# A vision-transformer layer on one core: rooms for the weight bounds, and the attention stage as a pipeline over image pairs

### What does this kernel compute?

```
h = concatenate(cls_tok, tokens(x))                    # 8 x 257 x 192
u = layernorm(h)
K = real(sum_n C*Bbar*exp(dA*l))                       # 192 x 257
h = h + irfft(rfft(u, 2L) * rfft(K, 2L))[:, :L]
x = layernorm(h)
logits = x @ w_gate                                    # 192 x 8
top_p, top_i = top_k(softmax(logits), 2); top_p /= sum(top_p)
o_k = gelu(x @ w_fc[:, :, top_i[k]]) @ w_proj[:, :, top_i[k]]
h = h + sum_k top_p[k] * o_k
```

### What does the change do?

1. Weight bounds: seven rooms in place of four buffers; seven pieces are searched by VectorE (one load for each of five rooms, two later ones in others), eleven are summed by ScalarE through two rooms. The transform matrices are loaded after the weights. ScalarE's list of work for the tokens is in another order.
2. The scales are computed before the first norms in VectorE's list.
3. Each transform of a pair is two frequency halves with a signal each. VectorE multiplies and adds each half; GpSimd adds none. Transforms, inverse transforms, transposes and logits of different pairs alternate in TensorE's list.
4. The second norm is on ScalarE (scale and bias), and so in front of its weight pieces.
5. Logits: the gate matrix, padded with zeros to 32 columns, is the stationary operand; four tiles give four strips of 32 partitions, which are copied and transposed back. The last positions are summed in four strips too, and the strips added by one more matmul.
6. One reciprocal square root on GpSimd for a pair's four tiles, where there were two.

```diff
+SEARCHED = [2, 3, 4, 5, 6, 16, 17]
+SUMMED = [n for n in range(2 * STAT_PIECES) if n not in SEARCHED]
...
+        STAT_ROOMS = (stage[:, 0, :], stage[:, 1, :], hroom[:, 0:WC], inv[:, :, :].rearrange("p k n -> p (k n)"),
+                      fwd[:, :, :].rearrange("p k n -> p (k n)"), uroom[:, WC:2 * WC], uroom[:, 2 * WC:3 * WC])
...
+            stat_load(0)
+            stat_load(1)
...
+            for n in range(2, 7):
+                stat_load(n)
...
+            for n in SUMMED[2:]:
+                sp.wait_ge(wsum_taken, SUMMED.index(n) - 1)
+                stat_load(n)
+            for n in SEARCHED[5:]:
+                sp.wait_ge(wmax_taken, SEARCHED.index(n) - 1)
+                stat_load(n)
             sp.dma_start(fwd[:, :, :], t["fwd"]).then_inc(four_in, 16)
             sp.dma_start(inv[:, :, :], t["inv"]).then_inc(four_in, 16)
...
-            for c in range(B // 2):
-                pool.wait_ge(prod_ready, c + 1)
-                pr = prod[:, c % 2].rearrange("p k (f n) -> p k f n", f=2)
-                for part, op in ((0, ALU.subtract), (1, ALU.add)):
-                    dst = yhat[:, 2 * part:2 * part + 2, 2 * c:2 * c + 2, :].rearrange("p f b d -> p f (b d)")
-                    last = nc.gpsimd.tensor_tensor(dst, pr[:, 2 * part], pr[:, 2 * part + 1], op)
-                last.then_inc(yhat_ready, 1)
...
+            def second_norm(c):
+                act.wait_ge(norm_ready, c + 1)
+                if c == 0:
+                    act.wait_ge(piece_low, 5)
+                for lt in range(2):
+                    for b in (2 * c, 2 * c + 1):
+                        j = 8 * lt + b
+                        nc.scalar.activation(xg[:, j, :], h[:, lt, b], ACT.Identity, scale=rstd[:, j:j + 1],
+                                             bias=nmr[:, j:j + 1]).then_inc(x_ready, 1)
+                x_high(c)
...
             act.wait_ge(scale_ready, 1)
-            high_parts(*range(9))
+            high_parts(*range(6))
+            for c in range(B // 2):
+                second_norm(c)
+                if c == 3:
+                    act.wait_ge(parts_ps, 1)
+                    nc.scalar.activation(last_parts[:, :], ps[:, 0, 0:D], ACT.Copy).then_inc(parts_sb, 1)
+                x_turned(c)
+                strips(c)
+                if c < 3:
+                    high_parts(*((6, 7, 8), (9, 10, 11), (12, 13, 14))[c])
...
+            def products(c, f):
+                n = 2 * c + f
+                dve.wait_ge(uhat_ps, n + 1)
+                re, im = (ps[:, 2 * f + k, 0:2 * D].rearrange("p (b d) -> p b d", b=2) for k in range(2))
+                kr, ki = (bc(khat[:, 2 * k + f], 1, 2) for k in range(2))
+                yr, yi = (yhat[:, 2 * k + f, 2 * c:2 * c + 2, :] for k in range(2))
+                own.inc(v.tensor_tensor(yr, re, kr, ALU.mult))
+                own.inc(v.tensor_tensor(cross[:, f, 0], im, ki, ALU.mult))
+                own.inc(v.tensor_tensor(yi, re, ki, ALU.mult))
+                v.tensor_tensor(cross[:, f, 1], im, kr, ALU.mult).then_inc(prod_ready, 1)
+                own.sync()
+                v.tensor_tensor(yr, yr, cross[:, f, 0], ALU.subtract).then_inc(yhat_ready, 1)
+                dve.wait_ge(prod_ready, n + 1)
+                v.tensor_tensor(yi, yi, cross[:, f, 1], ALU.add).then_inc(yhat_ready, 1)
...
+            scales()
+            first_norm(0)
+            first_norm(1)
+            dve.wait_ge(khat_ready, 1)
+            products(0, 0)
+            first_norm(2)
+            products(0, 1)
+            first_norm(3)
+            products(1, 0)
+            products(1, 1)
+            dve.wait_ge(scale_ready, 1)
+            low_parts(0, 1)
+            first_norm_last()
+            second_stats(0)
+            products(2, 0)
+            low_parts(2, 3, 4)
+            second_root(0)
+            products(2, 1)
+            second_stats(1)
+            products(3, 0)
+            second_root(1)
+            products(3, 1)
+            pair_logits(0)
+            low_parts(5, 6)
+            second_stats(2)
+            second_root(2, meanwhile=lambda: low_parts(7))
+            pair_logits(1)
+            low_parts(8)
+            second_stats(3)
+            second_root(3, meanwhile=lambda: low_parts(9))
+            last_positions()
+            low_parts(10)
+            pair_logits(2)
+            low_parts(11)
...
+            def logit_strips(c):
+                pe.wait_ge(xt_sb, c + 1)
+                for k, (w, rows) in enumerate(((wga, P), (wgb, D2))):
+                    for m in range(4):
+                        ins = mm(ps[TA * m:TA * m + TA, 6, 0:P], lhsT=w[:, :], rhs=xt[0:rows, k, m * P:(m + 1) * P],
+                                 start=k == 0, stop=k == 1)
+                ins.then_inc(strip_ps, 1)
...
+            transform(0)
+            transform(1)
+            pe.wait_ge(h_sb, 9)
+            pe.wait_ge(u00_ready, 1)
+            inverse(0)
+            transform(2)
+            inverse(1)
+            turn_x(0)
+            transform(3)
+            logit_strips(0)
+            inverse(2)
+            logits_back(0)
+            turn_x(1)
+            inverse(3)
+            logit_strips(1)
+            last_positions()
+            logits_back(1)
+            turn_x(2)
+            logit_strips(2)
+            pe.wait_ge(parts_sb, 1)
+            mm(ps[0:B, 1, 0:D], lhsT=C["strips"], rhs=last_parts[:, :], start=True, stop=True).then_inc(ylast_ps, 1)
+            logits_back(2)
+            turn_x(3)
+            logit_strips(3)
+            logits_back(3)
```

More of the change, by code:

```diff
@@ L121, in shape_constants @@
     put("regroup", where[:, None] == np.arange(P)[None, :])
+    put("strips", (p % TA)[:, None] == np.arange(B)[None, :])
     put("row0", (p == 0)[:, None] * np.ones((1, B)))
@@ L203, in vit_layer @@
         last_col = sb("last_col", [P, B, B])
-        wga = sb("wga", [P, NE])
-        wgb = sb("wgb", [D2, NE])
+        wga = sb("wga", [P, TA])
+        wgb = sb("wgb", [D2, TA])
+        last_parts = sb("last_parts", [P, D])
+        nmr = sb("nmr", [P, TILES])
         khat = sb("khat", [P, KT, D])
@@ L307, in vit_layer @@
         prod_at = at
-        prod, at = view(sroom, at, [P, 2, KT, 4 * D])
+        at += TILES * XW
+        cross, at = view(sroom, at, [P, 2, 2, 2, D])
+        xt, at = view(sroom, at, [P, 2, 4 * P])
+        xt_last, at = view(sroom, at, [P, 2, B])
+        lgt, at = view(sroom, at, [P, P])
+        assert at <= prod_at + 6144
+        at = prod_at + 6144
         xg_flat = sroom[:, at:at + 3 * WC]
@@ L347, in vit_layer, with stat_room, stat_loads @@
         o_sb = xg[:, 0:O_RING, :]
-        def stat_buffer(n):
-            return stage[:, n % 4, :] if n % 4 < 2 else uroom[:, (n % 4 - 1) * WC:(n % 4) * WC]
+        STAT_ROOMS = (stage[:, 0, :], stage[:, 1, :], hroom[:, 0:WC], inv[:, :, :].rearrange("p k n -> p (k n)"),
+                      fwd[:, :, :].rearrange("p k n -> p (k n)"), uroom[:, WC:2 * WC], uroom[:, 2 * WC:3 * WC])
+        def stat_room(n):
+            if n in SUMMED:
+                return SUMMED.index(n) % 2
+            k = SEARCHED.index(n)
+            return 2 + k if k < 5 else k
+        def stat_loads(n):
+            return 16 * sum(stat_room(m) == stat_room(n) for m in range(n + 1))
         def piece_buffer(n):
@@ L391, in vit_layer @@
         wsum_taken = sem("wsum_taken")
-        rates_in, logd_in = sem("rates_in"), sem("logd_in")
-        stat_in = [sem(f"stat_in{i}") for i in range(4)]
+        rates_in, logd_in, fk_in = sem("rates_in"), sem("logd_in"), sem("fk_in")
+        stat_in = [sem(f"stat_in{i}") for i in range(7)]
         piece_in = [sem(f"piece_in{i}") for i in range(8)]
@@ L440, in vit_layer, with root_tiles @@
         veps_ready, rstd_ready = sem("veps_ready"), sem("rstd_ready")
-        PAIR_ROOTS, LAST_ROOT = [(P, ((2 * c, 2 * c + 2), (8 + 2 * c, 10 + 2 * c))) for c in range(B // 2)], (B, ((16, 17),))
-        ROOTS = PAIR_ROOTS + [LAST_ROOT] + PAIR_ROOTS[:3] + [LAST_ROOT] + PAIR_ROOTS[3:]
+        ROOTS = ["half"] + [("first", c) for c in range(B // 2)] + ["last"] + [("both", c) for c in range(B // 2)] + ["last"]
+        def root_tiles(a, n):
+            if ROOTS[n] == "half":
+                return a[:, 0:B]
+            if ROOTS[n] == "last":
+                return a[0:B, 2 * B:TILES]
+            part, c = ROOTS[n]
+            if part == "first":
+                return a[:, B + 2 * c:B + 2 * c + 2]
+            return a[:, 0:2 * B].rearrange("p (l b) -> p l b", l=2)[:, :, 2 * c:2 * c + 2]
         block = ctx.enter_context(nc.Block())
@@ L568, in x_low @@
                                         ALU.subtract).then_inc(xlow_ready, 1)
-            root(5)
             root(6)
[L572 to L577, removed]
+            for k in range(B // 2):
+                root(7 + k)
                 x_low(k)
+            x_low(B // 2)
             def gather(i):
@@ L646, in weight_sums @@
             def weight_sums(count):
```

(154 more changed lines are left out.)

190 lines of the change are left out of this document (61 added, 129 removed).

### Where does the old version spend its time?

One profiled execution on the slowest core, in us unless ns is written; L12 is line 12 of the kernel. 1 busy time (PEld: TensorE's weight loads), 2 busy tenths in 40 slices (PEclk: granted clock), 3 DMA queues, 4 the chain that ended last, 5 costly groups with the idle time before them and its releaser, 6 DMA issues.

```text
span 399.5 us, 6751 instructions
## 1 busy us (share of the span) xinstructions
PE 286.7 (72%) x2182; PEld 216.0 (54%) x2182; DVE 248.5 (62%) x530; ACT 170.3 (43%) x253; POOL 206.7 (52%) x164
## 2 busy tenths in 40 slices
PE   0319166433988189888612599999999999999980
PEld 0217055422644045557512377888888787878760
DVE  4999864615678998878599535454545454545440
ACT  5939954434350041514540034444444444444430
POOL 3888887300214485445200626666757675766631
PEclk9999999665999769896555589999999999999996
DMA  5970005826620276433740112232323333332300
GB/s 137 219 294 9 6 9 146 290 91 226 173 103 0 73 192 166 141 113 75 244 156 10 51 11 44 38 49 37 54 39 52 49 43 50 40 54 24 32 9 0
DMA packets 22638, 35.47 MB, mean 89 GB/s; under 512 B 5430, under 2 KB 16300, under 8 KB 22606
## 3 DMA queue, kind: packets, MB, share of 16 engines
q1 hardware_dynamic: 13230, 26.90, 22.1%
q0 software_dynamic: 9088, 7.65, 13.2%
q10 hardware_dynamic: 288, 0.48, 0.6%
HBM read 29.43 MB, written 7.16 MB: 92 GB/s over the span
## 4 chain that ended last, share of the span: by engine, by line
PE 57%; DVE 14%; POOL 11%; DMA 7%; ACT 4%; issue 4%; SPq 0%; POOLq 0%; DVEq 0%; ACTq 0%
PE ps L1422 17%; PE ps L1439 10%; PE ps L1447 7%; PE ps L1382 6%; POOL sroom L539 6%; PE ps L1434 5%; POOL sroom L535 3%; DVE sroom L1023 3%; DMA stage<-w_proj 2%; PE ps L1357 2%; DVE u_last L910 2%; PE ps L1245 2%; PE ps L1358 2%; PE ps L1414 2%; PE ps L1368 2%
## 5 line engine op out<-in xcount | busy, mean ns | idle before, releaser
L592 POOL DMA_INDIRECT out<-sroom,idx x40 | 63.6, 1590 | 54.3 <-DVE sroom L1186 31.6
L1422 PE MATMUL ps<-wroom,sroom 128*128 x400 | 74.7, 336 | 0.5 <-DVE sroom L1171 0.5
L1193 DVE SCALAR_TENSOR_TENSOR sroom<-ps,wsc,sroom 128x768 f16<-128x768 f32 x40 | 40.7, 1018 | 45.8 <-ACT sroom L794 45.8
L583 POOL DMA_INDIRECT sroom<-x_rows,idx x40 | 42.7, 1069 | 38.2 <-DVE idx L1162 26.3
L794 ACT ACTIVATE sroom<-ps,wsc 128x768 f16<-128x768 f32 x40 | 36.0, 900 | 57.3 <-PE ps L1447 57.3
L791 ACT ACTIVATE sroom<-ps,wsc 128x768 f32<-128x768 f32 x40 | 36.0, 900 | 50.8 <-PE ps L1422 50.8
L1422 PEld LDWEIGHTS ps<-wroom,sroom 128*128 128x128 f16 x400 | 40.0, 100 | 23.7 <-issue 3.5
L547 POOL TENSOR_TENSOR rstd<-veps,mhalf 128x2 f32<-128x2 f32 (+1 forms) x18 | 15.8, 889 | 63.1 <-DVE veps L918 63.1
L539 POOL DMA_INDIRECT sroom<-px,id_sb x32 | 42.1, 1317 | 9.8 <-issue 9.8
L1439 PE MATMUL ps<-wroom,sroom 128*128 x480 | 46.7, 247 | 0.2
L1186 DVE TENSOR_SCALAR sroom<-ps,gate 128x192 f32<-128x192 f32 x40 | 16.7, 418 | 36.1 <-PE ps L1439 34.7
(11 more groups left out here) (244 smaller groups left out, 501.1 us busy)
## 6 DMA issues: line engine op xcount, KB each, us to landing
uroom<-w_proj SPq DMA_DIRECT2D x10, 512.0 KB, 3.7
stage<-w_fc SPq DMA_DIRECT2D x8, 512.0 KB, 6.5
stage<-w_proj SPq DMA_DIRECT2D x8, 512.0 KB, 4.1
uroom<-w_fc SPq DMA_DIRECT2D x4, 512.0 KB, 8.7
x_rows<-sroom SPq DMA_DIRECT2D x2, 800.0 KB
sroom<-w_fc SPq DMA_DIRECT2D x3, 512.0 KB, 6.2
stage<-w_fc SPq DMA_DIRECT2D x6, 256.0 KB, 4.4
uroom<-w_fc SPq DMA_DIRECT2D x6, 256.0 KB, 6.6
```

Of the source, the lines that this page charges most:

```text
L583: nc.gpsimd.indirect_dma_start(xs[:, r, :], None, x_rows, bass.IndirectOffsetOnAxis(ap=idx[:, i:i + 1].bitcast(U32), axis=0), bounds_check ...
L592: nc.gpsimd.indirect_dma_start(out_rows, bass.IndirectOffsetOnAxis(ap=idx[:, i:i + 1].bitcast(U32), axis=0), o_sb[:, i % O_RING, :], None, ...
L1193: v.scalar_tensor_tensor(out=hl[:, par].rearrange("p (k n) -> p k n", k=2), in0=ps[:, 2:4, 0:H // 2], scalar=h_scale, in1=hh[:, par].rearr ...
L1422: ins = mm(ps[:, half, 0:H // 2], lhsT=x3[:, par, x * P:(x + 1) * P], rhs=fc16[:, bass.ds(e * H + (w * N_FC + half * (H // 2)), H // 2)], ...
```

### What were the times without the change?

| | before |
|---|---|
| median of 3 runs | 398.86 us (394.13 to 400.32) |
| the profiled execution | 401.44 us, span 399.5 us |
| PE, VectorE (DVE), ScalarE (ACT), GpSimd (POOL) busy | 286.7, 248.5, 170.3, 206.7 us |
| 0 to 60 us: PE, DVE, ACT, POOL busy | 22.8, 49.6, 44.5, 45.4 us |
| 60 to 97 us | 15.1, 14.5, 16.4, 11.7 us |
| 104.5 to 142 us | 23.3, 32.0, 7.1, 11.9 us |
| 142 to 180 us | 35.7, 32.8, 12.1, 22.3 us |
| 180 to 208 us | 16.3, 21.0, 14.6, 7.8 us |
| 225 to 389 us (expert blocks) | 162.1, 78.2, 72.0, 100.9 us |

### What happened to the run time?

New time over old: 1.0763, so slower.

The changed kernel takes 426.97 us (425.62 to 428.62, four runs) beside 398.06 us of the kernel before: 1.0763 times as long, 95% interval 1.0668 to 1.0859. The profiled span grows from 399.5 to 426.8 us, by 27.3.

What follows compares the result with a forecast made beforehand. Up to the middle, one chain through VectorE, ScalarE and the weight loads was taken to bound the kernel. Gains of 5 + 0 + 4 + 1 + 5 = 15 us gave 384 us, range 373 to 397.

Steps and rivals of the forecast that it cites:

- the end moves by as much as the last logit does: Expert blocks behind the middle: untouched, they keep their length, so the kernel's end shifts exactly as far as the last logit.
- Weight bounds: Weight searches and sums before the first norms: last sum some 10 us sooner, about half given back, 5 us gained.
- The additions on VectorE: Image pairs: the small norm's wait goes, VectorE takes sixteen additions, about 7 us, mostly paid by moved norms: 0 net.
- The last positions: Their 32 matmuls ahead of the last inverse transform: 6.77 us become 3 us as strips behind it, 4 us gained.
- The overlap of transforms and products: Image pairs: transforms and products overlap earlier, worth 5 us.
- The end of the pairs: Last inverse transform to logits, 20 us: shorter logit matmuls cut about 5, weight pieces 12 to 14 cost 4: 1 gained.
- The way to slower that was named: Stretch up to the last logit: VectorE paces it, no gains arrive, additions cost 7 us, piece 14 4; about 410; slower 0.09.

### Why was the prediction wrong?

The prediction was 384 us, faster by 15. Measured were 426.97 us, slower by 28.9, beyond the range and the other way.

**Main cause: a store that waits behind a load that waits for another engine.** SyncE issues its transfers in the order of its list, and the store of the token rows stands behind the load of the last weight piece. That load reuses the buffer of piece 15 and waits for its low part on VectorE. The change moved that low part from ahead of the logits to behind the sort, so the rows were stored from 237.4 us (before: from 204.2), and the first gather, with its indices ready at 229.9, began at 247.2; in the kernel before it began at 220.2, 0.8 us behind its indices. With the stores put ahead of that load, and nothing else, the changed kernel took 412.91 us in place of 426.97; with the low parts of pieces 15 to 17 moved behind the sort, and nothing else, the kernel before took 413.87 us in place of 399.92. That is 14 us both times, of the 28.9 lost (18 in the second beside 395.85 us, the mean of those three executions of the kernel before that the ratio counts). In the profiled executions this wait is 16.5 of the 27.3 us; nearly all of the rest, the 10.5 us by which the last logits came late, is taken apart below.

**The step that failed: "the end moves by as much as the last logit does".** By it the prediction added up gains ahead of the logits alone. The expert blocks do keep their length (179.3 and 179.6 us from the first gather to the end), but they begin with the gather, and the gather needs the indices and the stored rows. The last logits came 10.5 us late and the gather 27.0. The moved low parts were part of the change, and the prediction did not follow them through the buffer to the load and on to the store behind it. And the last logit itself, which was to come 15 us sooner, came 10.5 later: the terms of the sum failed too, as the next parts say.

**Weight bounds: 5 us were expected, and 4.7 were lost at the first norms.** The prediction had the last sum come 10 us sooner with seven rooms, and half of that given back, as the scales now wait for the bounds' trip through memory ahead of the norms. ScalarE's last sum did end sooner, at 92.3 us in place of 96.2, but not by 10. VectorE's sum for the convolution's kernel, which was to come earlier, came 1.1 us later (73.46 for 72.39): on ScalarE a copy of pixels now stood behind 8.2 us of exponentials, at 63.2 in place of 53.6, and TensorE's matmuls for that sum behind it. The searches ended with a load of 8.13 us, and the bounds were ready at 96.4 us, 1.8 sooner than before. That the trip through memory would take back half was the wrong size: VectorE waits 8.3 us for it with the scales ahead of the norms, so the norms began at 106.4 in place of 101.75. With the scales back behind two norms, and the stores ahead of the load, the kernel took 402.34 us, 10.6 less than the 412.91 with the stores alone; with the scales alone put ahead in the kernel before, it took 403.81 beside 400.04.

**The additions on VectorE: the sizes were right.** The prediction set off a wait that disappears against additions that VectorE takes over, and put both together at 0. A norm of 8x192 fell from 7.13 to 0.37 us once GpSimd had no long additions beside it. The Trainium skill, on its page "SBUF — State Buffer" (section "Who interferes with whom"), says that GpSimd and a VectorE instruction of the kind of this norm can need the same pair of ports, and the later one then waits; the trace agrees, 7.13 us with the additions beside it, which had begun 0.06 us earlier, and 0.37 without. The sixteen additions at a spacing of 0.47 us make 7.5 us, where 7 were estimated. That the two cancel was not timed by itself.

**The last positions: right on TensorE, and not followed behind it.** Their matmuls, now in strips, take 1.51 us in place of 6.77, where 3 were estimated. But the strips have to be copied by ScalarE and summed once more; that copy stands behind the last pair's norm, and VectorE waited 8.3 us for the sum (185.2 to 193.5), with the copy of the third pair's logits behind it in its list.

**The overlap of transforms and products: 5 us were expected, and no run shows them.** From the begin of the first norm to the end of the last inverse transform it is 75.6 us before (101.75 to 177.39) and 69.5 after (106.40 to 175.95), 6 us less. But the last positions' matmuls, 6.77 us, also left this stretch, so with the overlap it was to be some 12 us shorter, and about half of that came. In the changed kernel the chain of waits stays on VectorE, and on GpSimd's roots between its norms, from 114.85 to 147.20 us: products, additions, norms and five low parts one behind the other. No run separates the overlap from the rest.

**The end of the pairs: 20 us were to become some 22, and became 32.** From the last inverse transform to the last logits it took 32.4 us, where it was 20.5. Forecast was a gain of 5 us by shorter logit matmuls, 3 us for the strips that now stand behind that transform, and 4 us given back, in that ScalarE's pieces 12 to 14 hold up the last norm; they did, for 3.2 us (186.5 to 189.7). Not forecast was that the last pair's transposes start 7.7 us behind that norm (191.5 to 199.2): TensorE has the sum of the strips and the third pair's logits ahead of them in its list, and then waits 5.4 us for a PSUM bank until VectorE has copied those logits, a copy that stands behind the last positions. Nor was it that three low parts stand ahead of the last logits' copy (204.6 to 208.3; TensorE had those logits at 205.8). With that copy ahead of the last positions and the three pieces behind the last norm, and the stores ahead of the load, the kernel took 405.08 us, 7.8 less than the 412.91 with the stores alone. The Trainium skill says that the queues of ScalarE, VectorE and GpSimd are strictly first in, first out ("PSUM — Partial Sum Buffer", section "Engine vs sequencer instructions"); the trace agrees, with ScalarE's norm starting at 189.64 as the three pieces ahead of it end (189.73).

**The way to slower that was named, VectorE pacing the stage at 410 us, isn't what made the kernel slower.** VectorE does pace part of the stretch, 32 us of it by the chain of waits (114.85 to 147.20). But from 97 to 204 us it is busy 66.4 of 107 us, and up to the last logits it waits for single events: 8.3 us for the bounds, 9.9 in three waits for pairs' logits, 8.3 for the last positions. With the stores ahead of the load, the scales behind two norms, and both edits at the end of the pairs together, and every addition still on VectorE, the kernel took 395.75 us, 0.989 times (0.983 to 0.995) the kernel before. So the rearrangement of the work gained about 4 us, and the orders in the lists lost about 31 (426.97 to 395.75, beside 398.06 and 400.04 for the kernel before).

### What carries over to other kernels?

When work is moved later in one engine's list, follow every buffer that it frees: the next load into that buffer waits, and so does every transfer that stands behind that load in the list of the engine that issues it, a store for another stage included. Ask for each stage what all of its inputs wait for, not only the one that came last before. A result that comes by a trip through memory is asked for behind the work that doesn't need it.

### What did the runs show of the hardware that had not been expected?

The wait between VectorE and GpSimd goes both ways, and over several instructions. With the high parts of pieces 12 to 14 behind the last norm, a subtraction of 8x64 on GpSimd took 3.81 us, beside three low parts on VectorE that took 3.66; it ended just behind them, at 201.30 and 201.14. In the changed kernel the same subtraction, ended before the low parts began, took 0.29. Nor has the wait gone entirely from VectorE: in the changed kernel the second norm of 8x192 took 1.82 us, beside two subtractions on GpSimd from 195.94 to 197.71. First the timeline of the changed kernel, then that of the run with the stores first and the end of the pairs changed:

```profile
196.00 1.82 DVE L974 TENSOR_SCALAR sroom<-h_last,mv,rstd 8x192 f32<-8x192 f32 x1 [0.66 <-POOL rstd L591]
...
204.22 0.29 POOL L602 TENSOR_TENSOR sroom<-sroom 8x64 f16<-8x64 f32 x1 [6.51 <-ACT sroom L817]
```

```profile
197.48 3.66 DVE L1065 SCALAR_TENSOR_TENSOR wroom<-uroom,wsc,wroom 128x1024 f16<-128x1024 f32 x3
197.49 3.81 POOL L606 TENSOR_TENSOR sroom<-sroom 8x64 f16<-8x64 f32 x1 [4.08 <-ACT sroom L821]
```

And SyncE itself takes time for a store: that of the last positions' output, eight rows, held it for 3.07 us in the changed kernel (233.77 to 236.84) and 3.05 in the kernel before, more than the two stores of 768 KB ahead of it (0.40 and 0.58), with the token rows' store behind it. What takes the time is not shown.
